# First FFN of a macaron block: gate and up of chunk pairs 2 to 4 as seven block products instead of eight

## What was changed

Gate and up of six chunks (4 to 9, three pairs) are computed by Strassen's scheme in Winograd's form. For a pair, the weights are 2 chunks by 2 halves of the 512 features, the tokens 2 halves of the features by 2 halves of 256 tokens. Eight block products become seven, each of 2 k-tiles x 3 matmuls of 256 tokens, so a pair's gate and up are 84 matmuls of 256 columns instead of 48 of 512. VectorE forms the weight sums s1, s2, s4 and one more (over the raw panel) for each pair, and once the four token blocks t1 to t4; both are split into high and low parts as all else. Partial sums are joined in PSUM by accumulation, by copies on ScalarE and by additions on VectorE. GpSimd adds n_hi and n_lo of all tokens once, and takes the low part of s12. The low parts of one panel per pair and of two down panels go from GpSimd to VectorE. The down projection of chunk c - 2 now follows gate and up of chunk c; in the three pairs it is placed whole, one behind the first two block products and one behind the last. The panels of the stream are put in another order, and the first attention weights wait for the buffers that the pairs use.

```diff
+WINO = [2, 3, 4]
+WINO_CHUNKS = [2 * p + e for p in WINO for e in range(2)]
+PLAIN = [c for c in range(NC) if c not in WINO_CHUNKS]
+MIX = [("g", 1), ("u", 1), ("g", 6), ("u", 6), ("g", 7), ("u", 7), ("g", 5), ("u", 5), ("g", 2), ("u", 2),
+       ("g", 4), ("u", 4), ("g", 3), ("u", 3)]
+
+
 FFN1_START = [("gu", 0), ("gu", 1), ("gu", 2), ("d", 0)]
-FFN1_STEP = [([("gu", c + 3)] if c + 3 < NC else []) + ([("d", (c + 1) // 2)] if c % 2 and c < NC - 1 else [])
-             for c in range(NC)]
-for step, panel in zip(range(6, 13), [("k", 0), ("q", 0, 0), ("q", 0, 1), ("v", 0), ("o", 0, 0), ("o", 0, 1)]):
-    FFN1_STEP[step].append(panel)
+FFN1_STEP = {0: [("gu", 3)], 1: [("d", 1), ("gu", 4)], 3: [("gu", 5)], 4: [("d", 2), ("gu", 6), ("gu", 7)],
+             6: [("gu", 8), ("gu", 9), ("d", 3)], 8: [("d", 4), ("gu", 10), ("gu", 11), ("gu", 12), ("k", 0)],
+             10: [("d", 5), ("gu", 13), ("q", 0, 0)], 11: [("d", 6), ("q", 0, 1)], 12: [("v", 0), ("o", 0, 0)],
+             13: [("o", 0, 1)]}
...
+            def mixed_product(pair, m, i):
+                b, half = WINO.index(pair) % 2, {"g": 0, "u": 1}[m]
+                dst = {1: mix_x, 2: mix_x, 3: mix_y, 4: mix_z, 5: mix_y, 6: mix_y, 7: mix_z}[i](m)
+                if i == 3:
+                    w_hi, w_lo = s4_hi[b][:, half, :, :], s4_lo[b][:, half, :, :]
+                elif i in (5, 6):
+                    w_hi, w_lo = s12_hi[b][:, i - 5, half, :, :], s12_lo[b][:, i - 5, half, :, :]
+                else:
+                    e, ks = {1: (0, slice(0, 2)), 2: (0, slice(2, KT)), 4: (1, slice(2, KT)), 7: (1, slice(0, 2))}[i]
+                    w_hi, w_lo = c_hi[b][:, e, half, ks, :], c_lo[b][:, e, half, ks, :]
+                if i <= 3:
+                    ks, tokens = {1: (slice(0, 2), EARLY), 2: (slice(2, KT), EARLY), 3: (slice(2, KT), LATE)}[i]
+                    m_hi, m_lo = n_hi[:, ks, tokens], n_lo[:, ks, tokens]
+                else:
+                    t = {4: 3, 5: 0, 6: 1, 7: 2}[i]
+                    m_hi, m_lo = t_hi[:, t, :, :], t_lo[:, t, :, :]
+                for k in range(2):
+                    pe.matmul(dst, w_hi[:, k, :], m_hi[:, k, :], start=i == 1 and k == 0, stop=False, skip_group_check=True)
+                    pe.matmul(dst, w_hi[:, k, :], m_lo[:, k, :], start=False, stop=False, skip_group_check=True)
+                    ins = pe.matmul(dst, w_lo[:, k, :], m_hi[:, k, :], start=False, stop=k == 1 and i in (2, 3, 4),
+                                    skip_group_check=True)
+                ins.then_inc(mixed_done, 1)
+
+            def mixed_products(pair, items):
+                e = WINO.index(pair)
+                for m, i in items:
+                    other = m == "u"
+                    copies, adds = made_before(pair, 6) + other, made_before(pair, 4) + other
+                    if i == 1:
+                        if not other:
+                            ready(("gu", 2 * pair))
+                        pe.wait_ge(*((mix_added, adds - 1) if e else (h_done, 2 * pair - 1)))
+                    elif i == 6:
+                        if not other:
+                            pe.wait_ge(s12_low_done, e + 1)
+                            pe.wait_ge(t_low_done, 2)
+                        pe.wait_ge(mix_copied, copies + 1)
+                    elif i == 7 and not other:
+                        ready(("gu", 2 * pair + 1))
+                    elif i == 5:
+                        pe.wait_ge(mix_copied, copies + 3)
+                    elif i == 2:
+                        pe.wait_ge(mix_copied, copies + 5)
+                    elif i == 3:
+                        if not other:
+                            pe.wait_ge(s4_low_done, e + 1)
+                        pe.wait_ge(mix_added, adds + 1)
+                    mixed_product(pair, m, i)
+
+            def all_down(c, tiles=range(QT)):
+                down_ready(c)
+                for a in tiles:
+                    ins = down(c, a)
+                if a == QT - 1:
+                    ins.then_inc(down_done, 1)
...
-            for c in range(NC):
-                if c >= 2:
-                    gate_up(c)
-
-                for d in [] if c < 2 else [0, 1] if c == 2 else [c - 1] if c <= FIRST_HELD else []:
-                    down_ready(d)
-                    for a in range(QT):
-                        ins = down(d, a)
-                    ins.then_inc(down_done, 1)
+            for c in range(2, 2 * WINO[0]):
+                gate_up(c)
+                all_down(c - 2)
+            for pair in WINO:
+                mixed_products(pair, MIX[:2])
+                all_down(2 * pair - 2)
+                mixed_products(pair, MIX[2:])
+                all_down(2 * pair - 1)
+            for c in range(2 * WINO[-1] + 2, NC):
+                gate_up(c)
+                if c == FIRST_HELD:
+                    all_down(c - 2)
+                    all_down(c - 1)
...
+            def sums(pair):
+                first, second = (raw[NUMBER["gu", 2 * pair + e] % RING][:, :].rearrange("p (m k n) -> p m k n", m=2, k=KT)
+                                 for e in range(2))
+                done = made_before(pair, 4)
+                dve.wait_ge(raw_in[NUMBER["gu", 2 * pair] % RING], 16 * (NUMBER["gu", 2 * pair] // RING + 1))
+                dve.wait_ge(raw_in[NUMBER["gu", 2 * pair + 1] % RING], 16 * (NUMBER["gu", 2 * pair + 1] // RING + 1))
+                if WINO.index(pair):
+                    dve.wait_ge(s12_low_done, WINO.index(pair))
+                dve.tensor_tensor(s12[:, 0, :, :, :], second[:, :, 0:2, :], second[:, :, 2:, :],
+                                  ALU.add).then_inc(sums_done, 1)
+                dve.wait_ge(sums_done, done + 1)
+                dve.tensor_tensor(s12[:, 1, :, :, :], s12[:, 0, :, :, :], first[:, :, 0:2, :],
+                                  ALU.subtract).then_inc(sums_done, 1)
+                dve.tensor_tensor(second[:, :, 0:2, :], first[:, :, 0:2, :], second[:, :, 0:2, :],
+                                  ALU.subtract).then_inc(sums_done, 1)
+                dve.wait_ge(sums_done, done + 2)
+                dve.tensor_tensor(s4[:, :, :, :], first[:, :, 2:, :], s12[:, 1, :, :, :],
+                                  ALU.subtract).then_inc(sums_done, 1)
+
+            def s4_low(pair):
+                b = WINO.index(pair) % 2
+                dve.wait_ge(sums_high_done, made_before(pair, 2) + 2)
+                dve.tensor_tensor(s4_lo[b][:, :, :, :], s4[:, :, :, :], f(s4_hi[b][:, :, :, :]),
+                                  ALU.subtract).then_inc(s4_low_done, 1)
+
+            def mix_tokens():
+                b11, b21 = n_early[:, 0:2, :], n_early[:, 2:, :]
+                b12, b22 = n_late[:, 0:2, :], n_late[:, 2:, :]
+                t1, t2, t3, t4 = (t_full[:, n, :, :] for n in range(4))
+                dve.wait_ge(n_full, 2)
+                dve.tensor_tensor(t1, b12, b11, ALU.subtract).then_inc(tokens_mixed, 1)
+                dve.wait_ge(tokens_mixed, 1)
+                dve.tensor_tensor(t2, b22, t1, ALU.subtract).then_inc(tokens_mixed, 1)
+                dve.tensor_tensor(t3, b22, b12, ALU.subtract).then_inc(tokens_mixed, 1)
+                dve.wait_ge(tokens_mixed, 2)
+                dve.tensor_tensor(t4, b21, t2, ALU.subtract).then_inc(tokens_mixed, 1)
+
+            def tokens_low():
+                for n in range(2):
+                    two = slice(2 * n, 2 * n + 2)
+                    dve.wait_ge(t_high_done, n + 1)
+                    dve.tensor_tensor(t_lo[:, two, :, :], t_full[:, two, :, :], f(t_hi[:, two, :, :]),
+                                      ALU.subtract).then_inc(t_low_done, 1)
+
+            def mix_unit(pair):
+                copies, silus, adds = made_before(pair, 6), made_before(pair, 3), made_before(pair, 4)
+                following = pair + 1 if pair + 1 in WINO else None
+                if following:
+                    sums(following)
+
+                dve.wait_ge(mix_copied, copies + 5)
+                dve.wait_ge(mixed_done, mixed(pair, "g", 5))
+                dve.tensor_tensor(silu_pair[:, 1, LATE], mix_y("g"), silu_pair[:, 1, LATE], ALU.add).then_inc(mix_added, 1)
+                dve.wait_ge(mix_copied, copies + 6)
+                dve.wait_ge(mixed_done, mixed(pair, "u", 5))
+                dve.tensor_tensor(up_late[:, LATE], mix_y("u"), up_late[:, LATE], ALU.add).then_inc(mix_added, 1)
+                if following:
+                    low(("gu", 2 * following + 1))
+
+                dve.wait_ge(mix_silu_done, silus + 1)
+                dve.wait_ge(mixed_done, mixed(pair, "g", 4))
+                dve.tensor_tensor(silu_pair[:, 1, EARLY], mix_z("g"), silu_pair[:, 1, EARLY], ALU.add).then_inc(mix_added, 1)
+                dve.wait_ge(mixed_done, mixed(pair, "u", 4))
+                dve.wait_ge(h_lo_done, 2 * pair)
+                dve.tensor_tensor(hf_pair[:, 0, EARLY], mix_x("u"), silu_pair[:, 0, EARLY], ALU.mult).then_inc(half_h_done, 1)
```

(180 more changed lines are left out.)

33 lines of the change are left out of this document (19 added, 14 removed).

## The computation

```python
def ffn(x):                      # _L0_ffn_ref, inner size 1792
    nx = x * rsqrt(mean(x * x) + 1e-5) * ln_w
    g = einsum('bsh,ih->bsi', nx, gate_w)
    u = einsum('bsh,ih->bsi', nx, up_w)
    return einsum('bsi,hi->bsh', silu(g) * u, down_w)
x = x + 0.5 * ffn(layernorm(x))
x = x + attention(layernorm(x))  # 32 heads, 8 kv heads of 128, causal, ALiBi with sqrt distance
x = x + 0.5 * ffn(layernorm(x))
```

## Baseline

| | |
|---|---|
| time, median of 3 runs | 296.92 us (296.7 to 297.05) |
| span of the profiled execution, slowest core | 294.4 us (cores: 293.8 to 294.4) |
| mean granted TensorE clock of the cores | 0.999 to 1.000 |
| TensorE busy | 289.8 us (98%), 1542 matmuls |
| VectorE, ScalarE, GpSimd busy | 45%, 55%, 54% |
| chain of waits that ended last | TensorE 95%, DMA 2%, VectorE 1% |
| DMA | 41.68 MB, mean 142 GB/s |

### Profiler output for the unedited kernel

The page is one execution under the profiler, slowest core; times in us unless marked ns, Lnnn a source line. Parts: engine busy times, 40 slices in busy tenths (PEclk is TensorE's granted clock), DMA queues, the critical chain, the costliest instruction groups (busy, mean ns, idle before and its releaser), DMA issues.

```text
span 294.4 us, 4097 instructions; the slowest of 8 cores (293.8 to 294.4 us)
## 1 busy us (share of the span) xinstructions
PE 289.8 (98%) x1542; PEld 249.1 (85%) x1542; DVE 132.6 (45%) x286; ACT 161.4 (55%) x315; POOL 157.6 (54%) x88
## 2 busy tenths in 40 slices
PE   8899999999999999999999999999999999999996
PEld 8898888888888888879889898898989898878885
DVE  3874211111111113683453636374535548357673
ACT  2467242333535443245885777747865858686741
POOL 3536625266876852246395097725956183479400
PEclk9999999999999999999999999999999999999999
DMA  6955514243353643003154338470766346147911
GB/s 156 325 198 206 176 47 142 71 124 109 129 196 110 194 142 142 2 0 79 67 160 134 136 93 264 145 213 12 256 165 169 119 140 219 71 143 233 292 48 36
DMA packets 12115, 41.68 MB, mean 142 GB/s; under 512 B 1344, under 2 KB 1600, under 8 KB 12096
## 3 DMA queue, kind: packets, MB, share of 16 engines
q1 hardware_dynamic: 12096, 41.43, 44.6%
HBM read 41.16 MB, written 0.26 MB: 141 GB/s over the span
## 4 chain that ended last, share of the span: by engine, by line
PE 95%; DMA 2%; DVE 1%; ACT 0%; SPq 0%; issue 0%
PE bank L916 24%; PE bank L914 24%; PE bank L915 24%; PE bank L1083 3%; PE bank L1118 3%; PE bank L1123 2%; PE bank L1119 2%; DMA raw<-w_gu_dram 2%; PE bank L971 2%; PE bank L1098 1%; PE bank L1106 1%; PE bank L1042 1%; PE bank L1100 1%; PE bank L922 1%; PE bank L937 1%; PE bank L981 1%
## 5 line engine op out<-in xcount | busy, mean ns | idle before, releaser
L402 POOL TENSOR_TENSOR gu_lo<-raw,gu_hi 128x1024 fp32r<-128x1024 f32 x18 | 46.1, 2570 | 44.3 <-ACT gu_hi L480 44.3
L402 POOL TENSOR_TENSOR wq_lo<-raw,wq_hi 128x1024 fp32r<-128x1024 f32 x16 | 38.7, 2437 | 36.3 <-ACT wq_hi L480 29.6
L914 PE MATMUL bank<-n_hi,gu_hi 128*128 128x512 f32 (+1 forms) x104 | 39.6, 381 | 0.0
L915 PE MATMUL bank<-n_lo,gu_hi 128*128 128x512 f32 (+1 forms) x104 | 39.6, 381 | 0.0
L916 PE MATMUL bank<-n_hi,gu_lo 128*128 128x512 f32 (+1 forms) x104 | 39.6, 381 | 0.0
L704 DVE TENSOR_TENSOR hf<-bank,silu 128x512 f32<-128x512 f32 x14 | 9.7, 691 | 65.6 <-ACT silu L500 65.6
L500 ACT ACTIVATE silu<-bank 128x512 f32<-128x512 f32 x14 | 8.4, 597 | 47.7 <-PE bank L916 46.9
L914 PE MATMUL bank<-d_hi,h_hi 128*128 128x512 f32 (+1 forms) x72 | 28.2, 392 | 0.0
L916 PE MATMUL bank<-d_hi,h_lo 128*128 128x512 f32 (+1 forms) x72 | 27.7, 384 | 0.0
L915 PE MATMUL bank<-d_lo,h_hi 128*128 128x512 f32 (+1 forms) x72 | 27.6, 384 | 0.0
L480 ACT CAST gu_hi<-raw 128x1024 fp32r<-128x1024 f32 x22 | 22.8, 1052 | 4.1 <-DMA raw<-w_gu_dram 4.1
(11 more groups left out here) (179 smaller groups left out, 738.2 us busy)
## 6 DMA issues: line engine op xcount, KB each, us to landing
raw<-w_gu_dram SPq DMA_DIRECT2D x23, 512.0 KB, 4.4
raw<-w_q_dram SPq DMA_DIRECT2D x16, 512.0 KB, 4.3
raw<-w_o_dram SPq DMA_DIRECT2D x16, 512.0 KB, 4.5
raw<-w_d_dram SPq DMA_DIRECT2D x12, 512.0 KB, 5.7
raw<-w_k_dram SPq DMA_DIRECT2D x4, 512.0 KB, 4.3
raw<-w_v_dram SPq DMA_DIRECT2D x4, 512.0 KB, 3.6
x_others<-x_dram SPq DMA_DIRECT2D x3, 256.0 KB, 6.8
raw<-w_gu_dram SPq DMA_DIRECT2D x2, 256.0 KB, 6.5
```

What stands on the lines that cost most here:

```text
L402: pool.tensor_tensor(lo, raw[w % RING][:, :], f(hi), ALU.subtract).then_inc(low_pool_done, 1)
L914: pe.matmul(dst, w_hi, m_hi, start=first, stop=False)
L915: pe.matmul(dst, w_hi, m_lo, start=False, stop=False)
```

## On the chip

| | before | after |
|---|---|---|
| time, median | 296.86 us (296.7 to 297.05) | 301.3 us (300.89 to 301.53) |
| span of the profiled execution, by core | 293.8 to 294.4 us | 298.0 to 299.7 us |
| the profiled execution's own time | not recorded | 301.46 us |
| mean granted TensorE clock of the cores | 0.999 to 1.000 | 0.988 to 1.000 |
| TensorE busy, matmuls | 289.8 us, 1542 | 290.8 us, 1650 |

What follows compares the result with a forecast made beforehand. The prediction took TensorE to bound the kernel: 296.9 us, less 2.4 us for three pairs' cheaper gate and up, plus 0.9 us of new waits, gave 295.4 us, range 294.2 to 297.4.

Steps and rivals of the forecast that it cites:

- TensorE bounds the FFN: First FFN: TensorE busy 10 of 10 us at clock 1.00, so time follows its columns if other engines deliver.
- three pairs give back 2.4 us: Gate and up of the pairs: 48 wide matmuls, 10.9 us, become 84 narrow, 10.1 us; 0.8 us saved a pair.
- 0.9 us for all new waits: Allowance for TensorE's waits: 0.3 to 1.5 us before the third pair's first down projection, perhaps 0.5 us elsewhere.
- the tail of a pair: After a pair's last product: 4.2 us of matmuls against VectorE work of 2.5 us alone, 4.5 us in the third pair.
- the longest collision the forecast had seen: VectorE's same subtraction took 0.69 us alone and 1.85 us beside one on GpSimd.
- part of 0.5 us: Waits elsewhere, perhaps 0.5 us, including the start, where GpSimd adds token blocks beside VectorE's row work.
- The strongest way to slower: VectorE starts units late; products 5 and 3 stall over 1 us each in all three pairs: 298 us; slower 0.13.

## Looking back

### Why the prediction was wrong

The main cause of the slowdown is that VectorE and GpSimd hold each other up ahead of the first pair. VectorE's queue between 25 and 45 us (products and low parts of h, four weight sums, four token blocks and their two low parts) is the path to the first pair's product 6 (the third of its fourteen block products in order of time, behind gate's and up's product 1 and a down projection), and an operation of it with both operands in SBUF takes longer when GpSimd is at a subtraction or addition: two weight sums and a token block took 2.8 to 2.9 us instead of 0.68 us, and a low part of h that met the end of one took 1.5 us. So TensorE stood still 3.1 us on every core. With only GpSimd's four subtractions of that time left out, VectorE's and ScalarE's work untouched, the stall vanished and the kernel took 297.45 us instead of 301.3 us; to the kernel before on the same chip the ratio is 0.9992, against 1.0147 for the whole change.

The sum of the slowest core, from its own trace: the start 1.96 us later, the stall 3.1 us, the low clock behind it 2.75 us, the arithmetic -2.1 us, makes 5.7 us, and its span grew from 294.0 to 299.7 us. Core 1, which kept its clock: 1.2 + 3.1 + 1.4 us of later waits - 2.1 us = 3.6 us, and its span grew by 4.0 us. The timed kernel lost 4.4 us. By the ratios it comes apart in the same way: the kernel with the start in order and GpSimd's subtractions of all three pairs left out stands at 0.9916, which is 2.5 us gained; with the start late again, and GpSimd's subtractions ahead of the first pair alone left out, at 0.9992, with the same 101.5 us of FFN behind the start, so the late start costs about 2.3 us; and the change itself stands at 1.0147, so the collisions ahead of the first pair cost about 4.6 us. The intervals of the three ratios are 0.9 to 1.4 us wide.

Point by point:

- TensorE bounds the FFN, so the columns set the time as long as the others deliver: right, but "as long as" was the whole case. TensorE's share of the chain of waits fell from 95% to 83%.
- A 256-column matmul costs 0.120 us and a 512-column one 0.227 us, so three pairs give back 2.4 us: nearly right. With no waits left the FFN from its first 512-column matmul on was 2.1 us shorter (101.50 to 101.54 us against 103.64 us), and that kernel, with the start in order, took 294.34 us against 297.05 us.
- 0.9 us for all new waits: this is the step that failed. The waits and the low clock came to 5.7 us in the FFN and start of core 1 and 7.8 us of core 3. Three things went wrong in it. The place: the forecast priced the tail of a pair, between its last product and the down projection that wants its rows, where the trace has 0.44 us on three cores and next to nothing on the others; the queue ahead of the first pair, where VectorE has the sums of a pair and the token blocks at once, was never walked. The size: the longest collision the forecast had seen was 1.85 us; an operation that starts just behind GpSimd's waits for the whole of it, 2.8 to 2.9 us, and while GpSimd has work in its queue the next one waits again. And the consequence: TensorE's clock was not in the sum. After the 3.3 us without a matmul its granted clock was 0.51 on core 3, 28 matmuls at 0.213 us instead of 0.120 us.
- The start was given part of 0.5 us, for what GpSimd adds beside VectorE's row work: the cause was right, the size was not. VectorE's normalisation took 2.57 us beside GpSimd's first addition, 0.55 us without it, and the first 512-column matmul came 1.1 to 2.5 us later. TensorE's wait for that normalisation can bring the clock down as well: in the kernel with the four subtractions left out, one core waited 1.9 us for it, had a granted clock of 0.57 over the 4 us behind it, and came to its first 512-column matmul 3.4 us later than before. With the addition placed one operation later the start was back at 22.3 to 23.1 us (21.9 to 22.7 us before the change); but then the additions pushed GpSimd's subtractions onto a third weight sum, the stall grew to 5.3 us, and that kernel took 302.5 us.
- The strongest way to slower, sums late on VectorE so that products 5 and 3 stall over 1 us in each of three pairs, 298 us: the right engine, the wrong place. The stall came once, before product 6 of the first pair; product 3, the pair's last, waited 0.98 us there, on the cores whose clock stayed up, and pairs two and three had no wait over 0.45 us.

The trace names ScalarE's copy as what released TensorE at the stall. With the copy moved up in ScalarE's queue product 6 came 3 us earlier, product 7, the next one, waited for VectorE instead, up to 1.9 us, and the kernel took 304.3 us (ratio 1.0210, 1.0164 to 1.0256). And it is not the amount of VectorE's work: with three more low parts on it, 3.7 us, taken off GpSimd, the kernel was faster, 300.2 us (ratio 1.0098, 1.0081 to 1.0115). Why the kernel with the copy moved up is slower than the change itself was read from its trace (three of the next pair's four sums beside GpSimd, the clock down twice on its slowest core, a wait of 1.4 us in the second FFN), but not isolated.

The Trainium skill has this rule in "SBUF — State Buffer", section "Who interferes with whom": a VectorE instruction with two SBUF inputs, or one in a 2-port mode, and a GpSimd instruction that reads SBUF exclude each other for the whole instruction, in order of issue. The traces agree: 2.57 to 2.9 us for the operations with operands in SBUF that started just behind one of GpSimd's, 0.68 us for the product with one operand in PSUM at the same time, and GpSimd's first addition 3.4 us instead of 2.35 us where it was moved behind a low part of VectorE's. On the clock, the Trainium skill, "TensorE: Matmul & The Clock Gate", section "What's actually happening", has an idle engine fall to 1.2 GHz; by that rule the half rate behind the 3.3 us gap is to be expected, and the trace agrees with 0.213 us for 256 columns, though three of eight cores kept 2.4 GHz through the same gap.

### What to carry to other kernels

Before TensorE's work is cut, walk the queue of every engine that must feed the shorter path, from the first operation that the change adds to the first one that waits for it, with each VectorE operation on two SBUF operands priced at what is left of the GpSimd operation beside it plus its own (here up to 2.9 us, not 0.69 us). GpSimd work that nothing waits for yet is not free: four subtractions of 2.4 us that TensorE never waited for cost this kernel 3.9 us (301.3 against 297.45 us). A low part taken from GpSimd onto VectorE can end the VectorE queue earlier, and a reordering on one engine has to be read again for what it meets on the other.

### What the runs showed of the hardware

- A collision costs by its phase. Of the same four weight sums two took 2.8 to 2.9 us, or three, in kernels that differ only in where one GpSimd addition stands; with GpSimd's subtractions left out or given to VectorE each took 0.68 us. With GpSimd's queue full, both engines take turns, VectorE at 2.8 to 2.9 us for 512 elements and GpSimd at 2.8 us instead of 2.4 us for 1024.
- A gap of 3.3 us in TensorE's stream left three cores at full clock, put two at the low clock for about 15 narrow matmuls (1.5 us), and three for 28 (2.7 us), in one execution. Since the low clock also let VectorE catch up, the cores that lost it then had no wait before product 3, where the others lost 1.4 us. Net, the longer stretch at the low clock cost a core about 1.1 us (107.3 to 107.4 us from the first 512-column matmul to the last of the FFN, against 106.25 us at full clock), and the shorter one nothing (106.1 us). A shorter gap can be followed by it too: in the kernel with the copy moved up, a wait of 1.9 us before product 7 was followed by the low clock on three of the five cores that had it.
- At the low clock a 256-column matmul takes 0.213 us from start to start; at the full one 0.120 us, so this form ran 1.78 times as fast, not twice.
